# Wide shared products issued per item: 564 matmuls of 512 columns become 1128 of 256

## Chip, cores and metric

One core of one Trainium2 chip. The metric is the device time of one execution in microseconds (us); of the kernel before three runs are shown, and the median is what a change is compared with.

## What is computed

Eight items, each a matrix of 256 tokens by 256 features, go through two layers, both with a residual.

- Layer 0 is a linear map with a LoRA part mixed per item: `x = x + (x W_base^T + b + 2 * lora(x, cond_8))`.
- Layer 1 is a mixture of gated MLPs with inner width 1024: a softmax of `cond_8` picks two of eight experts per item, `x = x + sum of w_e * mlp_e(x) + mlp_shared(x)`, where `mlp(x) = (gelu(x G) * (x U)) D`.

The shared MLP is the same for all items; the two routed ones differ from item to item.

## The kernel before

**Precision.** Each fp32 operand is split into a high part in fp32r and a rest ("hi" and "lo"). One product is three matmuls that add into one place in PSUM: `product` (lines 524 to 529) issues w_lo by x_hi (L527), w_hi by x_lo (L528) and w_hi by x_hi (L529). Each matmul has its own weight load (LDWEIGHTS, 128 by 128) on the row PEld.

**Tiling.** Items are taken in pairs (ITEMS = 2, four pairs). Features lie on partitions, tokens (T = 256 per item) along the columns, so a pair has PT = 512 columns, one PSUM bank. The inner width is cut into 8 chunks of 128. A pair has STEPS = 24 steps: in turn one shared chunk, then two routed quarters. A *shared step* takes one chunk of the shared weights for both items: x1 of both items is read as one operand of 512 columns through `x1_pair` (line 167). A *routed step* takes a quarter of one expert, that is two chunks, for one item: operands of 256 columns through `x1_chunk` (line 163), one chunk's result in each half of the bank.

**A step on TensorE** (`pair`, lines 633 to 647): `gate_up(it, s)` writes gate_ps and up_ps (two k-slices each), then `down(it, s - 2)` adds the step before last into out_ps0 and out_ps1, which collect all 24 steps of a pair. In matmuls: a routed step has 12 for gate, 12 for up and 12 for down, all 256 wide; a shared step has 6, 6 and 6, all 512 wide. After step 6 comes `lora` for the next pair (12 matmuls of 256 columns, into l0_ps), after step 11 `layer0` for the next pair (24 of 256 columns); the last pair has neither. The first shared step of the first pair is written apart, in `first_gate_up` (lines 594 to 607): its gate and up products are already done item by item, 256 columns at a time.

**What runs beside it.** ScalarE does the gelu (L297), the hi part of the hidden values (L309) and of the expert weights (L290); VectorE the product with up (L457, L460) and the lo parts (L388); SyncE loads weights and stores the output. Semaphores tie them together; a step's hidden values are needed two steps later. Pair 0, a loop over pairs 1 and 2 (L657), and pair 3 are three separate stretches of code.

Of the kernel before, what the change touches and what calls it, by code (L numbers as in the profile page):

```python
# [6 lines left out]
def cond_resid_kernel(nc, x, small, base_wT, experts, shared, outT, B, E):  # L7
# [18 lines left out]
    P = 128  # L26
    H, T = x.shape[0] // B, x.shape[1]
    KH = H // P
    ITEMS = 2
    PT = ITEMS * T  # L30
# [3 lines left out]
    CW = shared.shape[1]  # L34
    QUARTERS = experts.shape[0] // (E * P)
    QC = CHUNKS // QUARTERS
# [3 lines left out]
    STEPS = CHUNKS + ROUTED  # L40
    LORA_SCALE = 32.0 / 16.0
    MIX = 1.0 / 12.0
    GATE, UP, DOWN = 0, H, 2 * H
# [7 lines left out]
    HB = 3  # L51
    RAW = 4
    SPLIT = 4
# [9 lines left out]
    def earlier(it):  # L63

        return not isinstance(it, int) or it >= 1
# [6 lines left out]
    with ctx:  # L72
        def sb(name, shape, dt=F32):
            return ctx.enter_context(nc.sbuf_tensor(name, shape, dt))
# [17 lines left out]
        x1_hi, x1_lo = sb("x1_hi", [P, 2 * ITEMS * IC], F32R), sb("x1_lo", [P, 2 * ITEMS * IC], F32R)  # L92
# [11 lines left out]
        s_hi, s_lo = sb("s_hi", [P, CHUNKS, CW], F32R), sb("s_lo", [P, CHUNKS, CW], F32R)  # L104
        w_raw = sb("w_raw", [P, RAW, QW])
        w_hi, w_lo = sb("w_hi", [P, SPLIT, QW], F32R), sb("w_lo", [P, SPLIT, QW], F32R)
# [3 lines left out]
        hid_hi, hid_lo = sb("hid_hi", [P, HB, PT], F32R), sb("hid_lo", [P, HB, PT], F32R)  # L110
        y = sb("y", [P, KH, PT])

        def bank(name):
            return ctx.enter_context(nc.psum_tensor(name, [P, PT], F32))
# [3 lines left out]
        out_ps = [bank(f"out_ps{m}") for m in range(KH)]  # L118
# [37 lines left out]
        def parity(it):  # L156
            return it % 2 if isinstance(it, int) else it & 1
# [5 lines left out]
        def x1_chunk(tile, it, i, k):  # L163

            return tile[:, cols(parity(it) * (ITEMS * IC) + i * IC + k * T, T)]

        def x1_pair(tile, it, k):

            v = tile[:].rearrange("p (n t) -> p n t", t=T)
            start = parity(it) * (ITEMS * KH) + k  # L170
            if isinstance(start, int):
                return v[:, start:start + (ITEMS - 1) * KH + 1:KH, :]
            return v[:, bass.DynSlice(start, ITEMS, KH), :]

        def cols(start, n):
            return slice(start, start + n) if isinstance(start, int) else bass.ds(start, n)
# [344 lines left out]

        @block.tensor
        def _(pe):
            def product(out, w, x, start, stop):

                (wh, wl), (xh, xl) = w, x
                nc.tensor.matmul(out, wl, xh, start=start, stop=False)  # L527
                nc.tensor.matmul(out, wh, xl, start=False, stop=False)  # L528
                return nc.tensor.matmul(out, wh, xh, start=False, stop=stop)  # L529

            def lora(it):

                if earlier(it):
                    pe.wait_ge(x1_done, it * ITEMS)
                for i in range(ITEMS):
                    pe.wait_ge(mixed_b_hi_done, it * ITEMS + (i + 1))
                    pe.wait_ge(mixed_b_lo_done, it * ITEMS + (i + 1))
                    b = slice(i * H, (i + 1) * H)
                    for k in range(KH):
                        a = slice(k * P, (k + 1) * P)  # L540
                        ins = product(l0_ps[i][:, k * H:(k + 1) * H], (a_hi[:, a], a_lo[:, a]),
                                      (mixed_b_hi[:, b], mixed_b_lo[:, b]), True, True)
                    ins.then_inc(lora_ready, 1)

            def layer0(it):

                for i in range(ITEMS):

                    pe.wait_ge(x_hi_done, it * ITEMS + (i + 1))
                    pe.wait_ge(x_lo_done, it * ITEMS + (i + 1))  # L550
                    pe.wait_ge(w0_hi_done, it * ITEMS + (i + 1))
                    pe.wait_ge(w0_lo_done, it * ITEMS + (i + 1))
                    for m in range(KH):
                        for k in range(KH):
                            w = slice(k * H + m * P, k * H + (m + 1) * P)
                            c = slice(i * IC + k * T, i * IC + (k + 1) * T)
                            ins = product(l0_ps[i][:, m * T:(m + 1) * T], (w0_hi[:, i, w], w0_lo[:, i, w]),
                                          (x_hi[:, c], x_lo[:, c]), k == 0, k == KH - 1)
                    ins.then_inc(l0_ready, 1)

            def step_products(it, s):


                is_shared, n = KINDS[s]
                if is_shared:
                    return s_hi[:, n, :], s_lo[:, n, :], [
                        (0, slice(0, PT), lambda k: (x1_pair(x1_hi, it, k), x1_pair(x1_lo, it, k)))]
                i = n // (2 * QUARTERS)
                return w_hi[:, n % SPLIT, :], w_lo[:, n % SPLIT, :], [
                    (c * CW, slice(c * T, (c + 1) * T),  # L570
                     lambda k: (x1_chunk(x1_hi, it, i, k), x1_chunk(x1_lo, it, i, k))) for c in range(QC)]

            def gate_up(it, s, first):
                is_shared, n = KINDS[s]
                if s == 0:
                    pe.wait_ge(x1_hi_done, it * ITEMS + ITEMS)
                    pe.wait_ge(x1_lo_done, it * ITEMS + ITEMS)
                if not is_shared:
                    pe.wait_ge(w_hi_done, it * ROUTED + (n + 1))
                    pe.wait_ge(w_lo_done, it * ROUTED + (n + 1))  # L580
                elif first:
                    pe.wait_ge(s_hi_done, n + 1)
                    pe.wait_ge(s_lo_done, n + 1)
                hi, lo, groups = step_products(it, s)
                for ps, which, ready, free in ((gate_ps, GATE, gate_ready, gelu_done), (up_ps, UP, up_ready, hid_done)):
                    if not first or s >= 2:
                        pe.wait_ge(free, it * STEPS + (s - 1))
                    for at, out, x in groups:
                        for k in range(KH):
                            w = slice(at + which + k * P, at + which + (k + 1) * P)  # L590
                            ins = product(ps[s % 2][:, out], (hi[:, w], lo[:, w]), x(k), k == 0, k == KH - 1)
                    ins.then_inc(ready, 1)
# [16 lines left out]
            def down(it, s):  # L609
                is_shared, n = KINDS[s]  # L610

                pe.wait_ge(hid_hi_done, it * STEPS + (s + 1))
                pe.wait_ge(hid_lo_done, it * STEPS + (s + 1))
                if is_shared:
                    hi, lo, parts, width, at = s_hi[:, n, :], s_lo[:, n, :], 1, PT, 0
                else:
                    i = n // (2 * QUARTERS)
                    hi, lo, parts, width, at = w_hi[:, n % SPLIT, :], w_lo[:, n % SPLIT, :], QC, T, i * T
                for m in range(KH):
                    if s == 0 and earlier(it):  # L620
                        pe.wait_ge(y_done, it * KH + (m + 1 - KH))
                    for c in range(parts):
                        w = slice(c * CW + DOWN + m * P, c * CW + DOWN + (m + 1) * P)
                        h = slice(c * width, (c + 1) * width)
                        ins = product(out_ps[m][:, at:at + width], (hi[:, w], lo[:, w]),
                                      (hid_hi[:, s % HB, h], hid_lo[:, s % HB, h]), s == 0,
                                      s == STEPS - 1 and c == parts - 1)
                    if m == KH - 1:
                        ins.then_inc(down_done, 1)
                    elif s == STEPS - 1:  # L630
                        ins.then_inc(out_ready, 1)

            def pair(it, first=False, last=False):
                for s in range(STEPS):
                    if first and s == 0:
                        first_gate_up()
                    else:
                        gate_up(it, s, first)
                    if s >= LAG:
                        down(it, s - LAG)  # L640
                    elif not first:
                        down(it - 1, s - LAG + STEPS)
                    if not last:
                        if s == LORA_STEP:
                            lora(it + 1)
                        if s == L0_STEP:
                            layer0(it + 1)
# [12 lines left out]
            for s in range(STEPS - LAG, STEPS):  # L660
                down(PAIRS - 1, s)
# [45 lines left out]
```

## Time and profile before

| | us |
|---|---|
| three runs | 431.71, 432.21, 433.2 |
| median | 432.21 |
| the profiled execution, its own time | 431.95 |
| its span, first to last instruction | 430.1 |
| TensorE (PE) busy | 419.7 (98%) |
| weight loads (PEld) busy | 392.3 (91%) |
| VectorE (DVE) busy | 282.4 (66%) |
| ScalarE (ACT) busy | 230.0 (53%) |
| DMA, hardware queue | 38.7% of 16 engines' span |

How to read it: a matmul's recorded duration contains the time that its data needs through the array, so durations of neighbours overlap (276 to 399 ns recorded, while the starts are closer together). What a matmul costs in a stream is the distance from its start to the next start. In this text that distance is called its pace, and it is taken from a stretch between two starts, divided by the matmuls in it. The window view gives busy time and, in brackets, the records that touch the window, neighbours at its ends included, so its bracket is a little higher than the number of matmuls that start in it.

### The profile page before, as it was taken

How to read it: one execution, taken by the hardware profiler on the slowest of the kernel's cores; microseconds unless marked ns; L12 is line 12 of the kernel's file. 1: busy time of each engine (PE TensorE's matmuls, PEld its weight loads, DVE VectorE, ACT ScalarE, POOL GpSimd, SP SyncE). 2: the span in 40 equal slices, each digit the busy share in tenths (PEclk: the TensorE clock that was granted, in tenths of full speed). 3: DMA queues.
4: the chain of work that ended last, by engine and by line, in shares of the span. 5: the costliest groups of instructions: out<-in, count | busy, mean ns of one | idle time of the engine just before them, and what ended most of it. 6: DMA issues, size and time to landing. Idle time of an engine off the chain costs nothing.

```text
span 430.1 us, 8037 instructions
## 1 busy us (share of the span) xinstructions
PE 419.7 (98%) x3054; PEld 392.3 (91%) x3054; DVE 282.4 (66%) x369; ACT 230.0 (53%) x302; POOL 4.9 (1%) x9
## 2 busy tenths in 40 slices
PE   5899999999999999999999999999999999999996
PEld 4899999999999999999999999999999999999995
DVE  5799584886567577466667847568565666665643
ACT  5677463575556455365455745356545545555441
POOL 2100000000000000000000000000000000000000
PEclk9899999999999999999999999999999999999999
DMA  4864541373534442134543324423434543232001
GB/s 144 324 232 185 185 183 41 143 289 118 192 127 149 146 148 92 64 140 148 195 146 133 137 77 142 146 73 117 135 113 148 197 147 117 107 143 77 2 0 50
DMA packets 14076, 58.62 MB, mean 136 GB/s; under 512 B 1376, under 2 KB 3680, under 8 KB 14048
## 3 DMA queue, kind: packets, MB, share of 16 engines
q1 hardware_dynamic: 14048, 58.24, 38.7%
q8 instruction: 19, 0.31, 0.3%
q14 instruction: 9, 0.07, 0.1%
HBM read 56.14 MB, written 2.10 MB: 135 GB/s over the span
## 4 chain that ended last, share of the span: by engine, by line
PE 96%; DVE 1%; DMA 1%; ACT 0%; issue 0%; SPq 0%
PE gate_ps L527 10%; PE out_ps L527 10%; PE up_ps L527 10%; PE gate_ps L528 10%; PE up_ps L528 10%; PE gate_ps L529 10%; PE up_ps L529 10%; PE out_ps L529 10%; PE out_ps L528 10%; PE l_ps L527 1%; PE l_ps L529 1%; PE l_ps L528 1%; DMA x_in<-x 1%; DVE x L421 0%; DVE prob L367 0%; DVE w_lo L388 0%
## 5 line engine op out<-in xcount | busy, mean ns | idle before, releaser
L388 DVE TENSOR_TENSOR w_lo<-w_raw,w_hi 128x1536 fp32r<-128x1536 f32 x64 | 112.2, 1753 | 4.8 <-ACT w_hi L290 4.7
L297 ACT ACTIVATE gelu<-gate_ps 128x512 f32<-128x512 f32 x96 | 57.1, 595 | 98.5 <-PE gate_ps L529 98.5
L290 ACT ACTIVATE w_hi<-w_raw 128x1536 fp32r<-128x1536 f32 x64 | 94.9, 1483 | 0.0
L309 ACT ACTIVATE hid_hi<-hid 128x512 fp32r<-128x512 f32 x96 | 60.6, 631 | 61.7 <-DVE hid L457 42.7
L460 DVE SCALAR_TENSOR_TENSOR hid<-gelu,route_w,up_ps 128x512 f32<-128x512 f32 x64 | 47.7, 745 | 68.4 <-PE up_ps L529 43.7
L388 DVE TENSOR_TENSOR hid_lo<-hid,hid_hi 128x512 fp32r<-128x512 f32 x96 | 65.9, 686 | 19.0 <-ACT hid_hi L309 19.0
L527 PE MATMUL out_ps<-hid_hi,w_lo 128*128 128x256 f32 x256 | 70.9, 277 | 0.0
L529 PE MATMUL gate_ps<-x_hi,w_hi 128*128 128x256 f32 (+1 forms) x256 | 70.8, 277 | 0.0
L529 PE MATMUL up_ps<-x_hi,w_hi 128*128 128x256 f32 (+1 forms) x256 | 70.8, 277 | 0.0
L527 PE MATMUL gate_ps<-x_hi,w_lo 128*128 128x256 f32 (+1 forms) x256 | 70.8, 277 | 0.0
L527 PE MATMUL up_ps<-x_hi,w_lo 128*128 128x256 f32 (+1 forms) x256 | 70.8, 277 | 0.0
L528 PE MATMUL gate_ps<-x_lo,w_hi 128*128 128x256 f32 (+1 forms) x256 | 70.8, 277 | 0.0
L528 PE MATMUL up_ps<-x_lo,w_hi 128*128 128x256 f32 (+1 forms) x256 | 70.8, 277 | 0.0
L528 PE MATMUL out_ps<-hid_lo,w_hi 128*128 128x256 f32 x256 | 70.8, 277 | 0.0
L529 PE MATMUL out_ps<-hid_hi,w_hi 128*128 128x256 f32 x256 | 70.8, 276 | 0.0
L528 PEld LDWEIGHTS out_ps<-hid_lo,w_hi 128*128 128x128 f32 x256 | 48.1, 188 | 1.5
L527 PEld LDWEIGHTS out_ps<-hid_hi,w_lo 128*128 128x128 f32 x256 | 48.1, 188 | 1.4
L527 PEld LDWEIGHTS up_ps<-x_hi,w_lo 128*128 128x128 f32 x256 | 48.2, 188 | 0.0
L527 PEld LDWEIGHTS gate_ps<-x_hi,w_lo 128*128 128x128 f32 x256 | 48.2, 188 | 0.0
L528 PEld LDWEIGHTS up_ps<-x_lo,w_hi 128*128 128x128 f32 x256 | 48.1, 188 | 0.0
L529 PEld LDWEIGHTS gate_ps<-x_hi,w_hi 128*128 128x128 f32 x256 | 48.1, 188 | 0.0
L529 PEld LDWEIGHTS up_ps<-x_hi,w_hi 128*128 128x128 f32 x256 | 48.1, 188 | 0.0
(78 smaller groups left out, 622.4 us busy)
## 6 DMA issues: line engine op xcount, KB each, us to landing
w_raw<-experts SPq DMA_DIRECT2D x64, 768.0 KB, 4.5
s_raw<-shared SPq DMA_DIRECT2D x8, 384.0 KB, 3.1
x_in<-x SPq DMA_DIRECT2D x4, 512.0 KB, 4.8
outT<-y SPq DMA_DIRECT2D x8, 256.0 KB, 2.7
small_in<-small SPq DMA_DIRECT2D x1, 293.0 KB, 2.8
base<-base_wT SPq DMA_DIRECT2D x1, 256.0 KB, 4.8
```

Source lines behind the costliest of these rows:

```text
L290: nc.scalar.activation(w_hi[:, r % SPLIT, :], w_raw[:, r % RAW, :], ACT.Copy).then_inc(w_hi_done, 1)
L297: nc.scalar.activation(gelu[:, s % 2, :], gate_ps[s % 2][:], ACT.Gelu_apprx_tanh) \
L309: nc.scalar.activation(hid_hi[:, s % HB, :], hid[:, s % 2, :], ACT.Copy).then_inc(hid_hi_done, 1)
L388: return nc.vector.tensor_tensor(out, value, hi.bitcast(F32), ALU.subtract)
L460: ins = nc.vector.scalar_tensor_tensor(hid[:, s % 2, :], gelu[:, s % 2, :], w, up_ps[s % 2][:], ALU.mult, ALU.mult)
L527: nc.tensor.matmul(out, wl, xh, start=start, stop=False)
L528: nc.tensor.matmul(out, wh, xl, start=False, stop=False)
L529: return nc.tensor.matmul(out, wh, xh, start=False, stop=stop)
```

## The change

In shared steps the operand of both items is no longer read at once. `step_products` returns one group per item, `down` goes over a list of products, one per item, for the same weights; each product has 256 columns and its own three weight loads. `product` passes on a flag that lets two open sums share a bank: in `down` only the first product of a pair in each bank has start set, and none has stop.

```diff
-            def product(out, w, x, start, stop):
+            def product(out, w, x, start, stop, items_share_bank=False):
...
-                nc.tensor.matmul(out, wl, xh, start=start, stop=False)
-                nc.tensor.matmul(out, wh, xl, start=False, stop=False)
-                return nc.tensor.matmul(out, wh, xh, start=False, stop=stop)
+                nc.tensor.matmul(out, wl, xh, start=start, stop=False, skip_group_check=items_share_bank)
+                nc.tensor.matmul(out, wh, xl, start=False, stop=False, skip_group_check=items_share_bank)
+                return nc.tensor.matmul(out, wh, xh, start=False, stop=stop, skip_group_check=items_share_bank)
...
                 if is_shared:
                     return s_hi[:, n, :], s_lo[:, n, :], [
-                        (0, slice(0, PT), lambda k: (x1_pair(x1_hi, it, k), x1_pair(x1_lo, it, k)))]
+                        (0, slice(i * T, (i + 1) * T),
+                         lambda k, i=i: (x1_chunk(x1_hi, it, i, k), x1_chunk(x1_lo, it, i, k))) for i in range(ITEMS)]
...
                 if is_shared:
-                    hi, lo, parts, width, at = s_hi[:, n, :], s_lo[:, n, :], 1, PT, 0
+                    hi, lo = s_hi[:, n, :], s_lo[:, n, :]
+                    products = [(0, i * T, i * T) for i in range(ITEMS)]
                 else:
                     i = n // (2 * QUARTERS)
-                    hi, lo, parts, width, at = w_hi[:, n % SPLIT, :], w_lo[:, n % SPLIT, :], QC, T, i * T
+                    hi, lo = w_hi[:, n % SPLIT, :], w_lo[:, n % SPLIT, :]
+                    products = [(c * CW, c * T, i * T) for c in range(QC)]
...
-                    for c in range(parts):
-                        w = slice(c * CW + DOWN + m * P, c * CW + DOWN + (m + 1) * P)
-                        h = slice(c * width, (c + 1) * width)
-                        ins = product(out_ps[m][:, at:at + width], (hi[:, w], lo[:, w]),
-                                      (hid_hi[:, s % HB, h], hid_lo[:, s % HB, h]), s == 0,
-                                      s == STEPS - 1 and c == parts - 1)
+                    for n, (chunk, from_col, to_col) in enumerate(products):
+                        w = slice(chunk + DOWN + m * P, chunk + DOWN + (m + 1) * P)
+                        h = slice(from_col, from_col + T)
+                        ins = product(out_ps[m][:, to_col:to_col + T], (hi[:, w], lo[:, w]),
+                                      (hid_hi[:, s % HB, h], hid_lo[:, s % HB, h]), s == 0 and n == 0, False,
+                                      items_share_bank=True)
```

## Rows read from the trace of the kernel before

**Rows 1.** The page: span, busy time, and the granted clock in 40 slices.
```profile
span 430.1 us, 8037 instructions
PE 419.7 (98%) x3054; PEld 392.3 (91%) x3054; DVE 282.4 (66%) x369; ACT 230.0 (53%) x302; POOL 4.9 (1%) x9
...
PEclk9899999999999999999999999999999999999999
```

**Rows 2.** The page: the chain that ended last, share of the span by engine.
```profile
PE 96%; DVE 1%; DMA 1%; ACT 0%; issue 0%; SPq 0%
```

**Rows 3.** The two longest of PE's four waits: us in total, times, longest.
```profile
PE l_ps L527 <- DVE w_lo L388: 3.5, 1, 3.5
PE gate_ps L527 <- DVE x_lo L388: 1.7, 1, 1.7
```

**Rows 4.** Line 527, shared weights: count, duration min/median/max, first and last start, forms.
```profile
L527 PE MATMUL gate_ps<-x_hi,s_lo x66: 276/394/399, 16.7 to 411.6; 128*128 x32, 128*128 128x512 f32 x30, 128*128 128x256 f32 x4
L527 PE MATMUL up_ps<-x_hi,s_lo x66: 276/394/399, 17.5 to 413.0; 128*128 x32, 128*128 128x512 f32 x30, 128*128 128x256 f32 x4
L527 PE MATMUL out_ps<-hid_hi,s_lo x64: 388/398/399, 25.0 to 422.6; 128*128 128x512 f32 x64
```

**Rows 5.** Windows, PE alone: stretch, its length, busy (records), granted clock, DMA.
```profile
core 0: us, PE busy (x), PEclk, DMA share, GB/s
203.10:207.18 4.08, 4.08 (x39) 1.00 0.06 14
207.18:211.37 4.19, 4.19 (x20) 1.00 0.64 201
211.37:219.54 8.17, 8.17 (x74) 1.00 0.44 155
...
207.18:219.54 12.36, 12.36 (x93) 1.00 0.51 171
```

**Rows 6.** Timeline of PE, first shared step: its up products' start, and what follows.
```profile
17.51 0.28 PE L527 MATMUL up_ps<-x_hi,s_lo 128*128 128x256 f32 x1
...
19.55 0.28 PE L527 MATMUL gate_ps<-x_hi,w_lo 128*128 128x256 f32 x1
```

**Rows 7.** Timeline of PE and PEld: a matmul and the next weight load.
```profile
207.06 0.28 PE L529 MATMUL up_ps<-x_hi,w_hi 128*128 x1
207.07 0.19 PEld L527 LDWEIGHTS out_ps<-hid_hi,s_lo 128*128 128x128 f32 x1
```

**Rows 8.** Windows, PE alone: lora; the routed stretches after it; the last pair's place.
```profile
42.91:44.35 1.44, 1.44 (x15) 1.00 0.03 2
44.35:51.41 7.06, 7.06 (x62) 1.00 0.81 279
147.80:154.87 7.07, 7.07 (x63) 1.00 0.05 12
351.90:360.07 8.17, 8.17 (x74) 1.00 0.29 103
```

**Rows 9.** Windows, PE alone: next routed stretch; layer0; the routed stretch after that.
```profile
55.62:63.78 8.16, 8.16 (x73) 1.00 0.57 213
65.18:68.03 2.85, 2.85 (x25) 1.00 0.00 0
70.83:79.00 8.17, 8.17 (x73) 1.00 0.56 182
```

**Rows 10.** Timeline: a shared step's gate, its hidden values' last part, its down.
```profile
208.57 0.39 PE L527 MATMUL gate_ps<-x_hi,s_lo 128*128 x1
...
213.01 0.69 DVE L388 TENSOR_TENSOR hid_lo<-hid,hid_hi 128x512 fp32r<-128x512 f32 x1 [0.70 <-ACT hid_hi L309]
...
219.54 0.39 PE L527 MATMUL out_ps<-hid_hi,s_lo 128*128 128x512 f32 x1
```

**Rows 11.** Line 657, the loop over pairs, on PE's sequencer: duration ns, first and last start.
```profile
L657 PEldq COMPARE_BRANCH  x2: 76/155/234, 218.3 to 321.7; - x2
```

## Prediction

> **What bounds the kernel now.** I read the page first: TensorE is busy for 419.7 us of a span of 430.1 us, at the full granted clock in every slice but one early one [rows 1]. The chain that ended last goes through PE for 96% of the span [rows 2]. PE's waits all lie before the steady stream; the longest is 3.5 us, the next 1.7 us, each once [rows 3]. So from 16.7 us on, where the first gate matmul starts [rows 4], nothing makes PE wait, and only the pace of its own matmuls counts: a nanosecond on each of some 3,000 matmuls is 3 us.
>
> Then I took the pace from windows between starts of steps [rows 5]. A routed step has 36 matmuls of 256 columns in 4.08 us, 113.3 ns each. A shared step has 18 of 512 columns in 4.19 us, 232.8 ns each. Two of the narrow ones take 226.7 ns, less than one wide one. Clock and column count are the same in both, and the DMA share differs widely (0.06, 0.64, 0.44) without a trace in the narrow pace.
>
> **What the change does, part by part.** The wide matmuls go: 62 each for gate and up and 64 for down on line 527, where the 32 without a shape are those of the loop, and as many on lines 528 and 529 [rows 4]. (66 less the 4 that are narrow already makes 62.) That is 188 by 3, 564 in all; 1,128 narrow ones with as many weight loads come.
>
> *Pace of the new matmuls.* The trace has this very operation: the first shared step is done item by item, with the shared weights. From its first up product at 17.51 us to the next step at 19.55 us lie 18 matmuls, 2.04 us, 113.3 ns each [rows 6]. I take that pace.
>
> *The weight loads.* 564 are added. A load starts 0.01 us after the matmul before it starts [rows 7], so it runs beside that matmul. At 113.3 ns a pair of load and matmul fits, since routed steps do that all the time, so the loads cost nothing more; the cover is the matmul ahead, and were a load's recorded 0.19 us [rows 7] bare, 564 of them would cost 107 us, which no narrow stretch shows.
>
> *The sum so far.* One shared and two routed steps take 12.36 us [rows 5]. With all 108 matmuls narrow they take 108 x 113.3 ns = 12.24 us, 0.12 us less. There are 564/18 = 31.3 shared steps, so 31.3 x 0.12 = 3.8 us are saved.
>
> *What stands against it: the pace has a second value.* After the 12 matmuls of lora, which themselves run at 1.44 us/12 = 120 ns, the next 60 narrow matmuls take 7.06 us: 117.7 ns, not 113.3. It is the same after the second lora (7.07 us), where the DMA share is 0.05 against 0.81 [rows 8], and after the third (three such windows, two shown). In the last pair, which has no lora, the stretch of those steps is at the quick pace (8.17 us for 72) [rows 8]. So the slow pace isn't in the step's operands: lora puts the stream of loads and matmuls into a slower rhythm, and the rhythm stays for 60 matmuls without a sign of decay. What ends it is a shared step: the routed stretch behind it is back at 8.16 us for 72 [rows 9]. Layer0 is slow too (2.85 us for 24, 119 ns), and a shared step stands right behind it, after which the pace is quick again (8.17 us for 72) [rows 9]. The change takes exactly those wide steps away. Nothing else in the stream pauses, so the slow rhythm may live longer. Its price is 117.7 - 113.3 = 4.4 ns per matmul.
>
> How long, the trace doesn't show, and I bound it. Below: not beyond the 60 that are slow now, no cost. Above: from the first lora to the end. From there on, narrow, 17 steps of the first pair, 24 of each other and two last downs: 17 x 36 + 72 x 36 + 24 = 3,228 matmuls, of which 180 are slow already; 3,048 x 4.4 ns = 13.4 us. I take a value between: the slow rhythm goes on through the split shared steps as far as layer0, whose own operands and pace set the rhythm anew, and then the quick one returns, as it did within the first shared step after the start. That is 120 more slow matmuls in each of three pairs (48 of shared steps and 72 of routed ones), 360 x 4.4 ns = 1.6 us given back. It is nearer the lower end, since narrow streams come to the quick pace from the start [rows 6] and behind every wide step, and to the slow one behind lora alone.
>
> *Other engines.* Gate of a shared step starts at 208.57 us, its hid_lo is done at 213.70 us, its down starts at 219.54 us [rows 10]: 5.8 us in hand, and the split moves these by about 0.1 us. VectorE and ScalarE have 34% and 47% free [rows 1]. Nothing. If that cover went, a wait of PE on hid_lo would show.
>
> *PE's sequencer.* The loop's branch takes up to 0.23 us, twice [rows 11]; the branch at 218.3 us falls into a narrow stretch that has its normal 8.17 us [rows 5]. So nothing; at worst twice 0.23 us.
>
> *Start flags and the one-bank sums* change no count and no order of waits: nothing. The tail has routed steps alone and stays.
>
> **Sum.** -3.8 + 1.6 = -2.2 us. The profiled execution took 431.95 us, 0.26 us under the median of 432.21; on the median that gives **430.0 us**. About 0.3%, 1.3 us, is what a measurement of this kernel can tell from no change.
>
> **Rivals.**
> 1. *The slow rhythm stays for good* (slower). The first lora sets it, and without a wide matmul nothing undoes it. For: 60 matmuls in three places with no decay, through gate, up and down, other weights and step boundaries [rows 8]; the operands of a split shared step have the form of a routed step's. Against: layer0 and the start show that other entries don't end there. Price -3.8 + 13.4 = +9.6 us: **441.8 us**. It decides from 3.8 us / 4.4 ns = some 860 more slow matmuls on, about 290 or eight steps in each of three pairs; my forecast has 120.
> 2. *The slow rhythm ends at the first split shared step, as it does now* (faster): the whole 3.8 us, **428.4 us**. For: the split first step comes to 113.3 ns [rows 6]. Against: there it came from an idle engine, not from lora.
> 3. *A cost that each matmul bears, however wide* (slower): twice as many matmuls pay twice. If split steps alone ran at 117.7 ns, a pair would take 235.4 ns against 232.8, 2.6 ns more, 1.5 us in all: **433.7 us**. Against: a line through 256 columns at 113.3 ns and 512 at 232.8 ns has 119.5 ns for the added 256, more than the first 256 cost, so the fixed part would be -6 ns. The Trainium skill states such a cost (TensorE: Matmul & The Clock Gate, "Wait — 56ns, not 53.3ns?"): in a warm stream a matmul takes its columns at 2.4 GHz and about 2.5 ns. By it two halves are an estimated 2.5 ns dearer than a whole, some 1.4 us here. The trace disagrees on the wide one: 232.8 ns against the page's 215.7.
> 4. *Nothing that can be measured*: the split steps settle at some 116.4 ns, half of 232.8, and all cancels: 432 us. Neither pace in the trace is that.
>
> **How the numbers follow.** Forecast 0.40; rival 1 0.30; rival 2 0.19; rival 3 0.03; rival 4 0.08. Faster: 0.40 + 0.19, less 0.02 for a slow stretch somewhat longer than I take, 0.57. Same 0.08 + 0.02 = 0.10. Slower 0.33. Forecast and rivals 2 to 4 hold only 0.70, so the range must reach to rival 1: 428.0 (the whole saving and a little for spread) to 442.5 (the upper bound and the same). The forecast's own range is 428.9 to 431.0, from a slow rhythm over 40 to 200 more matmuls per pair (0.5 to 2.6 us given back).
>
> **What would show it.** Right: no row of 512 columns, PE with 3,618 matmuls, no new wait of PE; routed and shared steps 4.08 us each in pair 0 before lora and in pair 3; 4.24 us (36 x 117.7 ns) between lora and layer0. The steps behind the first layer0 decide: 4.08 us confirms, 4.24 us up to the last pair is rival 1. Step by step, shared steps over 4.08 us in the quick stretch would be rival 3. The forecast is wrong if the span isn't shorter by 1 to 3 us, or if PE waits on another engine.

## The result, and the profile after

The changed kernel takes 438.19 us (median of 4 runs, 435.89 to 439.06), the kernel before 432.7 us (4 runs, 431.71 to 434.34): ratio 1.0126, 95% interval 1.0085 to 1.0167. It is slower by 1.3%, where a gain of 0.5% was forecast. The profiled execution took 437.76 us with a span of 435.9 us, 5.8 us more than before in both.

The page of the changed kernel, the lines that answer to [rows 1] and [rows 2], and its line on the queue that brings instructions:

```profile
span 435.9 us, 9157 instructions
PE 422.6 (97%) x3618; PEld 420.3 (96%) x3618; DVE 282.6 (65%) x369; ACT 230.0 (53%) x302; POOL 4.9 (1%) x9
...
PEclk9799999999999999999978999999999999999999
...
q8 instruction: 32, 0.52, 0.5%
...
PE 96%; DVE 2%; issue 1%; DMA 1%; ACT 0%
```

The 564 more matmuls are there. Two things are new: the clock is below full in two slices in the middle of the span, and the chain has 1% "issue", time in which PE waited for nothing that the profile shows. The instruction queue, q8, has 32 packets; on the page of before its line reads:

```profile
q8 instruction: 19, 0.31, 0.3%
```

The waits of PE, to be held against [rows 3]:

```profile
PE gate_ps L527 <- issue: 3.7, 1, 3.7
PE l_ps L527 <- DVE w_lo L388: 2.7, 1, 2.7
```

One wait of 3.7 us stands now in the steady stream, with no semaphore behind it. The timeline of PE shows its place, the turn from pair 1 to pair 2:

```profile
221.34 0.28 PE L529 MATMUL out_ps<-hid_hi,s_hi 128*128 128x256 f32 x1
225.32 0.57 PE L527 MATMUL gate_ps<-x_hi,s_lo 128*128 x1 [3.70 <-issue]
225.69 0.41 PE L528 MATMUL gate_ps<-x_lo,s_hi 128*128 x1
225.90 0.41 PE L529 MATMUL gate_ps<-x_hi,s_hi 128*128 x1
```

and the line of the loop on PE's sequencer (duration ns min/median/max, first and last start), which answers to [rows 11], shows what PE did there:

```profile
L660 PEldq COMPARE_BRANCH  x2: 83/2644/5204, 219.5 to 329.3; - x2
```

The branch back to the head of the loop took 5,204 ns; before, the longest was 234 ns. The other branch, which leaves the loop, took 83 ns. Windows of the changed kernel, PE alone, as in [rows 5] (length, busy and records, granted clock, DMA):

```profile
17.92:44.07 26.15, 26.15 (x224) 1.00 0.56 207
45.51:66.71 21.20, 21.20 (x182) 1.00 0.52 186
66.71:69.53 2.82, 2.82 (x27) 1.00 0.00 0
69.53:147.04 77.51, 77.51 (x686) 1.00 0.46 162
148.48:169.68 21.20, 21.20 (x182) 1.00 0.26 84
...
221.35:225.32 3.97, 0.27 (x4) 0.89 0.58 182
225.32:232.29 6.97, 6.97 (x36) 0.58 0.17 67
...
258.21:279.41 21.20, 21.20 (x182) 1.00 0.25 83
282.23:431.71 149.48, 149.48 (x1321) 1.00 0.31 104
```

Read them in order. From the first step to the first lora 222 matmuls start in 26.15 us: 117.8 ns each, the slow pace from the very start. Behind lora come 180 in 21.20 us, again 117.8 ns, in each of the three pairs that have a lora. Behind layer0 (66.71 to 69.53) 684 in 77.51 us: 113.3 ns, to the next lora, and in the last pair to the end. So the slow rhythm goes exactly as far as layer0. Then the turn: 3.97 us from one start to the next, and behind it 36 matmuls in 6.97 us, most of them 213 ns apart, 256 columns at the lower level of 1.2 GHz, before the clock is back.

The account of this execution, against the profiled one of before: the forecast's own terms -2.2 us; the first step's up product starts at 17.92 us, not 17.51 [rows 6], +0.4; the slow start, 26.15 us less 222 x 113.3 ns, +1.0; the gap, 3.97 less 0.11 us, +3.9; the lower clock, 6.97 us less 36 x 113.3 ns, +2.9. Sum +6.0 us; the span has +5.8. The terms of +0.4 and +1.0 lie ahead of the loop and differ from execution to execution (e1 and e2 show a quick and a slow start). The other three runs of the changed kernel weren't profiled; their mean granted clock was 0.983, 0.983 and 0.992, against 0.984 in this one and 0.991 to 0.996 in the ten runs of e1 below, so in two of them the clock seems to fall as it does here.

### The profile page after: what moved, and what is told of

Read it like the earlier page. It is cut to its first block, busy times and chain, and to the rows that moved or that the text cites. A ratio compares the mean times of both kernels' runs of the same rounds, so it can differ in the third digit from the quotient of the medians.

```text
span 435.9 us, 9157 instructions
## 1 busy us (share of the span) xinstructions
PE 422.6 (97%) x3618; PEld 420.3 (96%) x3618; DVE 282.6 (65%) x369; ACT 230.0 (53%) x302; POOL 4.9 (1%) x9
## 4 chain that ended last, share of the span: by engine, by line
PE 96%; DVE 2%; issue 1%; DMA 1%; ACT 0%
PE gate_ps L527 10%; PE up_ps L528 10%; PE gate_ps L528 10%; PE gate_ps L529 10%; PE up_ps L527 10%; PE up_ps L529 10%; PE out_ps L528 10%; PE out_ps L527 10%; PE out_ps L529 10%; PE l_ps L527 1%; PE l_ps L529 1%; PE l_ps L528 1%; DMA small_in<-small 1%; DVE x L421 0%; DVE mixed_b_lo L388 0%
## 5 line engine op out<-in xcount | busy, mean ns | idle before, releaser
L529 PEld LDWEIGHTS out_ps<-hid_hi,w_hi 128*128 128x128 f32 x256 | 48.2, 188 | 0.0
L528 PEld LDWEIGHTS gate_ps<-x_lo,w_hi 128*128 128x128 f32 x256 | 48.1, 188 | 0.0
```

The source lines that it names most:

```text
L528: nc.tensor.matmul(out, wh, xl, start=False, stop=False, skip_group_check=items_share_bank)
L529: return nc.tensor.matmul(out, wh, xh, start=False, stop=stop, skip_group_check=items_share_bank)
```

## Experiments

The theory (A): PE's loop body has become so long that its head is no longer at hand when the branch goes back, and has to be fetched. The rival (B): narrow shared steps leave the sequencer too little work in hand at a border of pairs. Beside that stands the question what makes and ends the slow rhythm.

**e1: the loop written out, changed kernel.**

```diff
-            with pe.Fori(1, PAIRS - 1) as it:
+            for it in range(1, PAIRS - 1):
                 pair(it)
```

> The changed kernel, with TensorE's loop over pairs 1 and 2 written out (pairs 0 to 3 are then one straight stretch of code on PE; the other engines keep their loops). Theory A: the 5.2 us branch at the turn comes from jumping back to code that has to be fetched again. Then the turn costs nothing: the 3.9 us gap and the 2.9 us at half clock behind it go, span 435.9 - 6.8 = 429.1, time about 431 (430 if the first steps run at the quick pace). Rival B: narrow shared steps leave PE's sequencer too little lead at any border of pairs, loop or not: a gap stays at about 221 us and the time at 436 to 439. Both: 117.8 ns per matmul from each lora to the next layer0, 113.3 behind layer0.

430.22 us (10 runs), ratio to before 0.9952 (0.9923 to 0.9981). Windows of e1, PE alone; the third covers the place of the former turn:

```profile
17.20:42.30 25.10, 25.10 (x223) 1.00 0.61 227
43.74:64.94 21.20, 21.20 (x183) 1.00 0.51 187
...
216.00:225.00 9.00, 9.00 (x81) 1.00 0.54 177
```

No gap, full clock, the slow rhythm behind lora as before. Without the branch back the change gains what was forecast, within what can be told: against before the interval is 0.8 to 3.3 us less, and the forecast's 2.2 lies in it. That the median is only 0.2 us from the forecast owes something to luck, since the start alone moves an execution by 1.0 us. Rival B falls; theory A stands. In this execution the start was quick (25.10 us for 223 records, where the changed kernel had 26.15 us for 224).

**e2: the same edit in the kernel before**, as a control.

> The kernel before, with TensorE's loop over pairs 1 and 2 written out: control for e1. Theory A: its turn was a branch of 0.23 us that cost nothing, so no change, 432.2 within 0.6. Rival: written-out code is quicker or slower by itself (more code to fetch, fewer register operations): then this run moves as e1 does, by more than 1 us.

431.85 us (10 runs), ratio 0.9978 (0.995 to 1.0005): no change that can be told. The interval leaves room for a gain of up to 2 us from writing the loop out by itself; e1 lies 1.6 us under e2 in the same series. Its profile has something else (windows of e2, PE alone; the routed stretch behind the first whole wide step, then the one behind the wide step after lora):

```profile
29.94:38.42 8.48, 8.48 (x74) 1.00 0.84 337
...
56.73:64.90 8.17, 8.17 (x74) 1.00 0.55 206
```

This execution started slow, and 72 narrow matmuls take 8.48 us (117.8 ns) although a whole wide step stands ahead of them. A second wide step (38.42 to 42.61 us) doesn't end it either; the one behind lora does. So a wide step doesn't always end the slow rhythm.

**e3: only down is split.** `step_products` is as before, `down` as after.

```diff
                 if is_shared:
                     return s_hi[:, n, :], s_lo[:, n, :], [
-                        (0, slice(i * T, (i + 1) * T),
-                         lambda k, i=i: (x1_chunk(x1_hi, it, i, k), x1_chunk(x1_lo, it, i, k))) for i in range(ITEMS)]
+                        (0, slice(0, PT), lambda k: (x1_pair(x1_hi, it, k), x1_pair(x1_lo, it, k)))]
```

> Only down is split; gate and up of shared steps stay 512 wide. The loop body has 804 matmuls (before 756, changed kernel 900). Theory A (the loop body no longer fits where the sequencer keeps code): the branch is either short as before or long as after, according to where the limit lies; if short, no gap. Theory on the pace: wide gate and up products put the quick pace back in each shared step, so slow stretches are no longer than before, and the split saves 32 x (6 x 232.6 - 12 x 113.3 ns) = 1.2 us: about 431.0. If the branch is long: 436 to 438.

430.88 us (10 runs), ratio 0.9961 (0.9931 to 0.9991). Its branch:

```profile
L659 PEldq COMPARE_BRANCH  x2: 76/157/238, 218.4 to 321.6; - x2
```

Short, as before, with 804 matmuls in the body. The medians are 1.3 us apart, where the pace gives 1.2 (interval 0.4 to 3.0 us). This execution started slow as that of e2 did, and here the first wide gate and up products do end it: the 60 narrow matmuls up to the next shared down are quick (113.3 ns):

```profile
30.50:37.30 6.80, 6.80 (x63) 1.00 0.81 305
```

**e4: only gate and up are split.** `down` has one product of 512 columns in shared steps.

```diff
-                    products = [(0, i * T, i * T) for i in range(ITEMS)]
+                    products, width = [(0, 0, 0)], PT
...
-                        h = slice(from_col, from_col + T)
-                        ins = product(out_ps[m][:, to_col:to_col + T], (hi[:, w], lo[:, w]),
+                        h = slice(from_col, from_col + width)
+                        ins = product(out_ps[m][:, to_col:to_col + width], (hi[:, w], lo[:, w]),
```

> Only gate and up are split; down of shared steps stays 512 wide. The loop body has 852 matmuls, nearer to the changed kernel's 900. Theory A: if the limit lies below, the branch takes some 5 us, a gap of about 4 us follows and the clock falls to its lower level behind it: 436 to 437; if it lies above, no gap. Theory on the pace: six wide matmuls of down in each shared step suffice to put back the quick pace, slow stretches as before; the split saves 31 x (12 x 233.3 - 24 x 113.3 ns) = 2.5 us: about 429.7 without the gap.

432.74 us (10 runs, 430.54 to 435.48), ratio 0.9991 (0.995 to 1.0031). Its branch and the wait behind it:

```profile
L660 PEldq COMPARE_BRANCH  x2: 82/1723/3364, 216.7 to 321.0; - x2
```

```profile
PE gate_ps L527 <- issue: 1.1, 1, 1.1
```

With 852 matmuls the branch is long: 3.4 us, of which PE's queue covers all but 1.1 us here, and the clock stays up (granted clock 1.00 from 222 to 229 us) in this execution, the shortest of the ten (430.54 us). I had expected 436 to 437 for a long branch, so the size was off; the median is 3.0 us over the 429.7 expected without a gap. What the other nine runs lost at the turn is not shown. Their range of 5 us by itself doesn't point to the branch: the kernel before ranges as widely in the same series (430.14 to 435.98 in 31 runs), and it too was profiled only once.

On the rhythm, windows of e4: the 60 matmuls behind lora, and, after the six wide ones of down, the 24 split gate and up products:

```profile
43.79:50.85 7.06, 7.06 (x62) 1.00 0.79 282
52.26:54.98 2.72, 2.72 (x25) 1.00 0.00 0
```

117.7 ns, then 113.3: six wide matmuls are enough to end the slow rhythm behind lora.

**e5: a long body with wide shared products.** The kernel before; lora and layer0 alone in pieces of 64 columns.

```diff
+                        for q in range(0, H, 64):
+                            bq = slice(i * H + q, i * H + q + 64)
-                        ins = product(l0_ps[i][:, k * H:(k + 1) * H], (a_hi[:, a], a_lo[:, a]),
-                                      (mixed_b_hi[:, b], mixed_b_lo[:, b]), True, True)
+                            ins = product(l0_ps[i][:, k * H + q:k * H + q + 64], (a_hi[:, a], a_lo[:, a]),
+                                          (mixed_b_hi[:, bq], mixed_b_lo[:, bq]), True, True)
...
```

> The kernel before, all shared products 512 wide, its loop kept; lora and layer0 alone are done in pieces of 64 columns, four for one, so that the loop body grows from 756 to 864 matmuls (e3 had 804 and a short branch, e4 852 and a long one, the changed kernel 900). Theory A (the length of the loop body): the branch at the turn takes 3 to 6 us and PE starts no matmul for 1 us or more there, though no shared product was touched. Rival (narrow shared steps at the turn): the branch stays at some 0.24 us and no gap. In both the added 432 matmuls cost time of their own, some 40 to 60 us.

523.62 us (one run). The pieces cost more than I had expected, 91.5 us, in part because the clock fell around them (its mean is 0.941 in this run); that doesn't bear on the question. The branch does:

```profile
L660 PEldq COMPARE_BRANCH  x2: 83/2232/4380, 285.7 to 413.4; - x2
```

```profile
PE gate_ps L527 <- issue: 2.2, 1, 2.2
```

864 matmuls in the body, every shared product outside the first step 512 wide, and the branch takes 4.4 us. So it is the length of the body, not split shared steps at the turn. In order of that length: 756 matmuls (before) 0.23 us, 804 (e3) 0.24, 852 (e4) 3.4, 864 (e5) 4.4, 900 (changed kernel) 5.2. Each of these stands for one profiled execution.

The queue for instructions tells the same (packets and MB of the whole run). First e3, loop kept, short branch; then e2, loop written out; then e4, loop kept, long branch; last e1, the changed kernel's work written out:

```profile
q8 instruction: 20, 0.33, 0.3%
```

```profile
q8 instruction: 24, 0.39, 0.4%
```

```profile
q8 instruction: 30, 0.49, 0.4%
```

```profile
q8 instruction: 29, 0.48, 0.4%
```

In e3 the second pass of the loop fetches nothing: the queue has no packet between 211 and 324 us, and before has none between 204 and 324 us, which covers the second pass in both. The changed kernel has nine between 218.5 and 324 us, the first of them at 222.4 us, inside the long branch (219.5 to 224.7 us), and e4 has eight between 219 and 324 us. With its 32 packets in all, the changed kernel fetches no less than e1, which runs straight through (29). So the long branch is one that waits for code.

The Trainium skill (Runtime: NRT & Kernel Launch, "Instruction fetch mechanics") says that TensorE's instruction memory holds 128 KiB, that is 2048 instructions, refilled in blocks of 16 KiB, and that a taken branch whose target lies outside the current window of two pages must first fetch the target page. That such a branch stalls for a fetch agrees with the runs, but neither 2048 instructions nor two pages fit as the limit of this loop. The runs have it below 2048: with two instructions to a matmul, the body of e3 has 1,608 and stays, that of e4 has 1,704 and does not; with the register operations, waits and branch that the traces list for a pass, 108 and 104, these are 1,716 and 1,808. What the difference is made of (whole blocks, code fetched ahead) wasn't tried. And a window of two blocks is too small: before, the branch went back over 1,512 instructions, nearly six blocks of 256, in 0.23 us.

**e6: lora's operand moved.** e1 with two unused tiles around it.

```diff
+        sb("b_offset", [P, 48])
         mixed_b_hi, mixed_b_lo = sb("mixed_b_hi", [P, 2 * H], F32R), sb("mixed_b_lo", [P, 2 * H], F32R)
+        sb("b_offset_rest", [P, 80])
```

> e1 (the changed kernel, PE's loop written out) with 192 bytes left free before the operand of lora and 320 behind it; everything else keeps its place modulo 512 bytes. Theory: lora is at 120 ns because its moving operand and its weights lie at the same place modulo 512 bytes, so that their reads meet, and that sets the slow rhythm; then lora goes to 113 to 118 ns, the steps behind it to 113.3, and 3 x 180 x 4.4 ns = 2.4 us are saved against e1: about 428. Rival: it comes from lora's flags or its PSUM bank; then all stays as in e1, 430.2.

429.07 us (8 runs), ratio 0.9928 (0.9903 to 0.9952), whose interval overlaps that of e1. Windows of e6, PE alone, lora and the 60 matmuls behind it:

```profile
42.16:43.58 1.42, 1.42 (x14) 1.00 0.00 0
43.58:50.65 7.07, 7.07 (x63) 1.00 0.80 282
```

Lora comes from 120 to 118 ns and the slow rhythm behind it stays: 7.07 us for 60. My theory on the place of the data falls.

**e7: lora later, with six wide matmuls behind it.** e1 with two edits.

```diff
-    X_STEP, LORA_STEP, W_STEP, L0_STEP, X1_STEP = 3, 6, 8, 11, 13
+    X_STEP, LORA_STEP, W_STEP, L0_STEP, X1_STEP = 3, 8, 8, 11, 13
...
-                    for at, out, x in groups:
+                    parts = groups
+                    if s == LORA_STEP + 1 and which == GATE:
+                        parts = [(0, slice(0, PT), lambda k: (x1_pair(x1_hi, it, k), x1_pair(x1_lo, it, k)))]
+                    for at, out, x in parts:
```

> e1 with lora issued after step 8 instead of 6, and the gate product of step 9, which then follows it, left 512 wide (6 matmuls); all else narrow. Theory: six wide matmuls end the slow rhythm, as six of down did in e4, so only lora itself is slow; layer0 is as before. Against e1 180 slow matmuls per pair go, 2.4 us, less 0.05 us for each wide gate: about 428. Rival 1: the wide matmuls don't end it (as the first two wide steps of e2 did not), and the steps to layer0 stay at 117.8: about 429.5. Rival 2: VectorE waits for lora, issued two steps later, and PE then for VectorE: a wait of PE on w0 or x shows at layer0, 430 or more.

427.6 us (6 runs), ratio 0.9891 (0.9862 to 0.9921): the fastest of all, by 1.1% under before. Windows of e7, PE alone: lora, the six wide matmuls, the 96 up to layer0:

```profile
51.95:53.39 1.44, 1.44 (x14) 1.00 0.01 4
53.39:54.80 1.41, 1.41 (x9) 1.00 0.00 0
54.80:65.68 10.88, 10.88 (x97) 1.00 0.47 182
```

10.88 us/96 = 113.3 ns: behind lora and six wide matmuls the pace is quick, and PE has no new wait. Rivals 1 and 2 of this run fall. But the run has two edits, and no narrow matmul stands between lora and the wide ones. So it doesn't show by itself that the wide ones end a slow rhythm; lora's later place may not have set one. That six wide ones can end it is shown by e4.

## Why the prediction was wrong

**The step that failed** is "PE's sequencer", which I put at nothing, "at worst twice 0.23 us". I took the branch's duration as a price that stays, and looked only at whether the queue covers it. The change made the loop body longer by 144 matmuls and their loads, and that takes the branch to 5.2 us. The gap is 3.9 us, and the clock falls behind it for 2.9 us more. The gap and the clock together are 6.8 us, more than the whole difference of 5.8. e1, without the branch back, has neither, and gives 430.22 us, beside the 430.0 forecast. Of the signs in the prediction "no new wait of PE" failed, and that wait leads to the turn; a wait of PE on another engine, the one it names for being wrong, did not come. That the step was to be looked for is clear afterwards: the instruction queue of before had 19 packets (0.31 MB) for four passes of which two share their code, and 288 instructions were added to that loop.

**What held.** PE is the bound. The split matmuls run at 113.3 ns and save what was worked out: e3, which has a third of them, 1.3 us between the medians, for 1.2 worked out (interval 0.4 to 3.0). The slow rhythm goes through the split shared steps as far as layer0 and ends there, three times of three, at 117.8 ns. VectorE and ScalarE make PE wait nowhere new. The added weight loads cost nothing: split steps with theirs run at the 113.3 ns of routed ones.

**What was off besides.** The start: I took the quick pace there from one execution. Of the nine profiled executions here it is slow in three, those of the changed kernel (1.0 us), e2 and e3. "What ends it is a shared step" is true behind lora and in e3, and not at the start of e2. That layer0 ends the slow rhythm came true; the reason I gave, that its own operands and pace set the rhythm anew, was not tested.

**The rivals.** None had the mechanism. Rivals 1 and 3 had the sign. Rival 1's price of 9.6 us rests on a slow rhythm to the end, which the windows exclude. Rival 2's return to 113.3 ns at the first split shared step isn't there: all 180 matmuls up to layer0 are slow. Rival 3's dearer split steps aren't either, since in the quick rhythm they run at 113.3, and no stretch settles at rival 4's 116.4. That the measured time lies within the wide range is luck: it stands at a place for which there was no case of mine.

**Open.** Why the pace has two values, what sets the one or the other at the start, and why layer0 ends the slow one. The place of lora's data alone isn't it (e6). Whether the branch varies from execution to execution, which would be one reading of the wide spread of the runs of before and of e4, isn't shown either.

## What to carry to other kernels

Where a loop's body grows, count its instructions on the engine that bounds, weight loads included, and look at the branch's duration and the instruction queue's packets: the cost stands at the turn, far from the edit, and a stalled TensorE can pay a second time while its clock is low. Written out, the same work keeps its gain, here 0.5%. And take the cost of a matmul from the distance of starts in the stream it will stand in: a small product from elsewhere, here lora, can set the pace of hundreds that follow.

## What the runs showed of the hardware that I had not expected

- A backward branch on PE, one profiled execution each, took 0.23 us with 756 matmuls in the body, 0.24 with 804, and 3.4, 4.4 and 5.2 us with 852, 864 and 900.
- Behind a stretch of 3.97 us with almost no work the granted clock had a mean of 0.58 over the next 36 matmuls, most 213 ns apart, against 113.3 ns at 2.4 GHz.
- Narrow matmuls with their loads have two steady paces, 113.3 and 117.8 ns, each kept over hundreds of matmuls (684 at the quick and 222 at the slow one in the changed kernel), and 512 columns take 232.8 ns, more than two of 256 at the quick pace and less than two at the slow one.
